# A block of constant matmuls at the start and a new written order of the engines, in a one-core transformer kernel

### What is the reference?

```python
# x: (8, 512, 256) float32; every batch element goes through the four layers
x = x + attn_a(layernorm(x))   # 16 heads; each query sees 44 keys: the 41 nearest, and those 96, 128, 384 back
x = x + ffn(layernorm(x))      # sigmoid encoder, router, 8 experts (top 2), sigmoid, decoder, layernorm
x = x + attn_b(layernorm(x))   # 16 heads, full causal softmax attention
x = x + ffn(layernorm(x))      # the same weights again

def attn_a(x):
    q, k, v = split(x @ w_qkv)
    scores = einsum('bhtd,bhtjd->bhtj', q, k[idx] * (1 + scale_embed)) * scale + pos_bias
    return einsum('bhtj,bhtjd->bhtd', softmax(scores), v[idx]) * if_gain @ w_out
```

### What was edited?

Once the block of ones is in place, PE multiplies it 28 times by itself, repeated to 512 columns, into bank 7, ahead of its waits for the constants. Nothing reads the results. The written orders of all five queues are replaced, with one length corrected: 0.9 to 0.87 us for PE's part of three out of four product sets. The orders hold the same phases. The kinds of instructions are otherwise the same.

```diff
@@ local_phases
-        p.put(("prod", q), ("DVE", ...), ("PE", 0.9 if r < 3 else 1.3 if g == NG - 1 else 1.1))
+        p.put(("prod", q), ("DVE", ...), ("PE", 0.87 if r < 3 else 1.3 if g == NG - 1 else 1.1))
@@ ORDERS, the first line of DVE and of ACT; the lists of DVE, POOL, PE, ACT and SP differ all along
-        "A0.0x2 S0.0 A0.0x2 S0.0 A0.1x17 A1.0 A0.1x6 A1.0 S0.0 A0.1 S0.0 A0.2x2 A0.6 A1.0x2 A0.2 A0.6 A0.2 A0.4x2 "
+        "A0.0x2 S0.0 A0.0x2 S0.0 A0.1x15 A1.0 A0.1x4 A1.0 A0.1x4 S0.0 A0.1 S0.0 A1.0x2 A0.2x2 A0.6x2 A0.2x2 A0.4x2 "
...
-        "S0.0 A0.0x4 S0.0 A0.0 S0.0x3 A0.1 A0.0 A0.1 A0.0x2 A0.1x4 A1.0 S0.0 A1.0 A0.2x4 A1.0x2 A0.4x10 A0.8 A1.0x2 "
+        "S0.0 A0.0x4 S0.0 A0.1 S0.0 A0.0x3 A0.1 A0.0 S0.0x2 A1.0 A0.1x4 A1.0 A0.2x3 A1.0x4 S0.0 A0.2 A0.4x10 A0.8 "
@@
 BANKS = 8
+EARLY = 28
 SETUP_BANKS = (5, 6)
@@
         @block.tensor
         def _(pe):
+            pe.wait_ge(setup_dve, 1)
+            for _ in range(EARLY):
+                nc.tensor.matmul(bank[7][:], ones_b[:], ones_b[:].unsqueeze(1).broadcast_to([P, 4, P]), start=True,
+                                 stop=True)
+
             pe.wait_ge(pack_a_loaded, 16)
             pe.wait_ge(setup_pool, 10)
```

More of the change, by code:

```diff
@@ L170, in local_phases @@
             needs.append(("prod", USED_BY[q], "PE"))
-        p.put(("prod", q), ("DVE", 0.067 * len(runs(q)) + 0.534 * len(of), *needs), ("PE", 0.9 if r < 3 else 1.3 if g == NG - 1 else 1.1))
+        p.put(("prod", q), ("DVE", 0.067 * len(runs(q)) + 0.534 * len(of), *needs), ("PE", 0.87 if r < 3 else 1.3 if g == NG - 1 else 1.1))
         if r == 3:
```

### What did one profiled run look like?

One profiled execution on the slowest core, in us unless ns is written; L12 is line 12 of the kernel. 1 busy time (PEld: TensorE's weight loads), 2 busy tenths in 40 slices (PEclk: granted clock), 3 DMA queues, 4 the chain that ended last, 5 costly groups with the idle time before them and its releaser, 6 DMA issues.

```text
span 1647.1 us, 29575 instructions
## 1 busy us (share of the span) xinstructions
PE 1531.2 (93%) x11156; PEld 936.3 (57%) x11171; DVE 1261.9 (77%) x3077; ACT 805.7 (49%) x1546; POOL 142.1 (9%) x160
## 2 busy tenths in 40 slices
PE   5689999999899989999899999999999999898988
PEld 2274575456654567554765557555565556556556
DVE  7959866997679866898677986879785996854834
ACT  4043545527355454545446273553536455364555
POOL 1010110000101020010200002000110101000000
PEclk9899999999999999999999999999999999899999
DMA  9140360004500163002710046000540015304000
GB/s 328 31 168 14 113 212 1 5 13 176 172 2 17 40 229 81 4 1 79 242 44 2 16 147 202 2 17 1 217 131 3 15 56 191 91 2 135 22 2 27
DMA packets 50715, 133.93 MB, mean 81 GB/s; under 512 B 6320, under 2 KB 22640, under 8 KB 46096
## 3 DMA queue, kind: packets, MB, share of 16 engines
q1 hardware_dynamic: 50576, 132.03, 24.6%
HBM read 80.86 MB, written 46.04 MB: 77 GB/s over the span
## 4 chain that ended last, share of the span: by engine, by line
PE 64%; DVE 24%; DMA 4%; issue 3%; ACT 2%; POOL 2%; SPq 0%; DVEq 0%; POOLq 0%; ACTq 0%
PE bank L1806 25%; DVE arena_AB L1573 11%; PE bank L2082 6%; PE bank L1895 6%; PE bank L2095 6%; PE bank L1967 3%; PE bank L1915 3%; PE bank L2002 3%; PE bank L1979 3%; DVE bank L1624 2%; PE bank L1832 2%; DMA arena_AB<-band 2%; POOL rstd_F L1190 1%; PE bank L1935 1%; DVE stats_F L1478 1%
## 5 line engine op out<-in xcount | busy, mean ns | idle before, releaser
L1573 DVE TENSOR_TENSOR arena_AB<-qT,kT 128x2048 f32<-128x2048 f32 (+3 forms) x240 | 398.2, 1714 | 6.6 <-ACT kT L1267 3.9
L1624 DVE CUSTOM_DVE_ANT_0 bank<-bank,causal_b 128x512 f32<-128x512 f32 (+3 forms) x512 | 234.4, 522 | 49.0 <-PE bank L1967 48.2
L1895 PE MATMUL bank<-arena_AB,slot_w 128*32 128x512 f32 x1408 | 194.0, 614 | 21.6 <-DVE arena_AB L1573 21.3
L1339 ACT ACTIVATE arena_AB<-bank 128x512 f32<-128x512 f32 (+1 forms) x352 | 170.2, 577 | 78.3 <-PE bank L1983 78.0
L1374 ACT ACTIVATE arena_F<-bank,kept 128x512 f32<-128x512 f32 (+1 forms) x256 | 155.4, 680 | 26.2 <-PE bank L1806 25.1
L2095 PE MATMUL bank<-kept,arena_F 128*128 128x256 f32 x512 | 121.3, 382 | 1.8 <-issue 0.9
L1806 PE MATMUL bank<-cont_hi,by_cont 128*128 128x512 f32 (+3 forms) x289 | 122.0, 426 | 1.0 <-DVE cont_lo L1704 0.9
L1806 PE MATMUL bank<-arena_F,kept 128*128 128x512 f32 (+1 forms) x272 | 119.2, 576 | 2.1 <-DVE arena_F L1723 1.9
L1190 POOL TENSOR_TENSOR rstd_F<-var_eps_F,minus_half 128x4 f32<-128x4 f32 (+1 forms) x34 | 43.8, 1287 | 885.9 <-DVE var_eps_F L1489 885.9
L2082 PE MATMUL bank<-arena_F,kept 128*64 128x512 f32 (+1 forms) x512 | 116.3, 587 | 0.4 <-ACT arena_F L1374 0.2
L1806 PE MATMUL bank<-cont_lo,by_cont 128*128 128x512 f32 (+3 forms) x289 | 109.2, 381 | 0.0
(11 more groups left out here) (243 smaller groups left out, 2723.0 us busy)
## 6 DMA issues: line engine op xcount, KB each, us to landing
arena_AB<-band SPq DMA_DIRECT2D x32, 1344.0 KB, 7.4
arena_AB<-stacks SPq DMA_DIRECT2D x64, 384.0 KB
stacks<-qT SPq DMA_DIRECT2D x48, 256.0 KB, 2.9
band<-arena_AB SPq DMA_DIRECT2D x32, 328.0 KB, 4.2
stacks<-xnT SPq DMA_DIRECT2D x32, 256.0 KB, 2.6
band<-kT SPq DMA_DIRECT2D x4, 1352.0 KB, 20.2
stacks<-xn SPq DMA_DIRECT2D x16, 256.0 KB, 3.2
v<-V SPq DMA_DIRECT2D x8, 306.0 KB
```

The source lines that it names most:

```text
L1339: nc.scalar.activation(p_T[n % RS][:, cols[0]:cols[-1] + 1, 0:w], ps[:, 0:len(cols) * w].rearrange("p (c q) -> p c q", c=len(cols)), ACT.E ...
L1573: ins = nc.vector.tensor_tensor(prod[SET_AT[i]][:, col:col + c, :], qT[:, hf, :].unsqueeze(1).broadcast_to([P, c, T]), k, ALU.mult)
L1624: ins = nc.vector.tensor_tensor_reduce(out=s, in0=s, in1=causal[:, (TT - 1 - i) * P:T], scale=-1.0, scalar=BIG, op0=ALU.add, op1=ALU.min, ...
L1895: ins = nc.tensor.matmul(ps[HS * col:HS * (col + 1), :], slot_w[:, slot(n), :], prod[SET_AT[i]][:, col, :], start=r == 0, stop=False, skip ...
```

### How fast was the old version?

| What | Value |
|---|---|
| median of 3 runs | 1649.36 us |
| the profiled execution, own time | 1649.2 us |
| its span | 1647.1 us |
| PE busy (matmul) | 1531.2 us, 93% |
| DVE busy | 1261.9 us, 77% |
| ACT busy | 805.7 us, 49% |
| POOL busy | 142.1 us, 9% |
| mean granted TensorE clock | 0.981 |
| chain that ended last: PE, DVE, DMA | 64%, 24%, 4% |

### What happened to the run time?

The edit hardly moved the run time (-0.39%).

| What | Before | After |
|---|---|---|
| median of 7 runs each | 1649.15 us | 1642.49 us |
| lowest to highest | 1644.37 to 1650.89 us | 1639.84 to 1645.60 us |
| ratio, 95% interval | | 0.9961, 0.9949 to 0.9972 |
| span of the profiled execution | 1647.1 us | 1643.6 us |
| mean granted clock | 0.981 | 0.981 |

What follows compares the result with a forecast made beforehand. The prediction took one chain through PE's projections to DVE's products to bound the start, and the order of all engines as the larger term. 2.2 us less from the start and 1.5 from the orders gave 1645.7 us, range 1638 to 1653.

Steps and rivals of the forecast that it cites:

- 2.2 us less from the start: At the start: 1.8 us from projections at the later pace plus at most 0.40 us from faster transposes.
- 1.5 us less from the orders: Order of all engines: filling the 41 to 123 us stretch a little better gains 1.5 us, some 5 us either way.
- The block of 28 matmuls would end before the transposes: At the start: 28 matmuls take 11.9 us at low clock, 6.4 at high; PE was free from about 1 to 9.8.
- The projections behind them would save 1.8 us: In the starting chain: twelve projection matmuls at the later 0.46 us pace take about 3.0 us, saving 1.8 us.
- What is saved at the start would move the end: What the projections save moves DVE's products ahead; the start's sum was 2.2 us less.
- DVE works without a break for 20.68 us: From the start of its products at 18.71 us, DVE was said to run without idling for 20.68 us.
- The room: From 41 to 123 us PE was busy 61.58 of 82 us, leaving about 20 us for a new order to fill.
- The rival: Packed stages: PE waits for DVE or a transfer, 8 us lost against 2.2 won; slower by over 0.2%: 0.18.

### Why was the prediction right in direction and where its steps missed?

The main cause of the gain is the order of four neighbouring phases, two on GpSimd and two on DVE, at one hand-over near 1385 to 1420 us. In the old order GpSimd did the closing power of a feed-forward stage (F12, behind the causal attention B5) first and only then the far-key products of the last two tiles of the last local attention (A7). These then ran beside DVE's close of F12, whose eight instructions took 5.29 us in place of 3.36; DVE's copies for A7's last tile waited behind the close, and PE waited 2.38 us for the copies. Behind that wait the granted clock was 0.71 from 1400 to 1405 us, with the swaps 1.00; a later fall to 0.50, near 1410 us, stands in both. With only those neighbours swapped in the old kernel it took 1643.68 against 1648.44 us, ratio 0.9968 (0.9956 to 0.9979); the whole change measured 0.9961 (0.9949 to 0.9972). The two ends agree: with the new order only from 1200 us on the ratio was 0.9969 (0.9953 to 0.9984), with the new order only up to there it was 0.9995 (0.9980 to 1.0009).

All eight traces part at the same place. The time from the end of B5's last addition, near 1311 us, to that of A7's, near 1403 us:

| Order at the hand-over | Kernels | us |
|---|---|---|
| old | before; block alone; new order up to 1200 us only | 94.0; 93.6; 94.9 |
| new | after; without the block; new order from 1200 us only; gap at the start filled | 91.1; 91.3; 89.7; 89.6 |
| old with the swaps | two swaps | 90.0 |

Behind that point the old and new orders need about the same time, 241.4 to 242.5 us and 241.5 to 243.5 us. Ahead of it, B5's last addition ended at 1308.3 to 1313.1 us with the old order there and at 1310.6 to 1313.7 us with the new one. The wait of 2.38 or 2.39 us and the low clock right behind it are in the three kernels of the first row and in no other.

The prediction said 1645.7 us, 2.2 us less from the start and 1.5 us less from the orders, with some 5 us either way. The time was 1642.49 us, inside the range of 1638 to 1653 us, but the gain was 6.7 us by the medians and not 3.7. Point by point:

- The block of 28 matmuls would end before the transposes and let them run at full clock. Right: it ran from 1.23 to 9.81 us, and the eight transposes took 1.06 us in place of 1.94.
- The projections behind them would save 1.8 us. This step failed in the profiled execution: PE idled 1.76 us between transposes and projections, the clock fell to 0.50, and the first product started 0.63 us earlier, not 2.2 us. With the block alone on the old orders the clock stayed high over a gap of 1.72 us and the first product was 2.33 us earlier. So the size was right where the clock held: of the four kernels with the block and an open gap, one lost it in its profiled execution.
- What is saved at the start would move the end. The runs neither show nor exclude it: with the block alone the total was 0.9993 (0.9980 to 1.0006), about 1.2 us less, and the 2.2 us lie in that interval. The traces don't agree either: with the block alone the lead fell from 2.3 us at the first product to 1.5 us at 100 us and 0.4 us at 206 us; with the block, the old order up to 1200 us and the new one behind, it was 2.2 us at the first product, 2.2 us at 100 us and 2.6 us at 206 us. With seven more constant matmuls in the gap the first product came another 1.42 us sooner than in the changed kernel; the total, 0.9963 (0.9947 to 0.9979), is too uncertain to show whether that reached the end. "DVE works without a break for 20.68 us" was true and said nothing of the 8.7 us that DVE idles before 100 us, waiting for PE.
- The orders would give 1.5 us. This term was mis-sized: without the block, and all else changed, the ratio was 0.9965 (0.9951 to 0.9978), about 5.8 us.
- The room was placed in the stretch from 41 to 123 us, where PE is busy for 61.58 of 82 us. That was wrong: after the change it was busy for 61.29 us there, at a clock of 0.85 in place of 0.90. The gain came from a hand-over some 1300 us later that the prediction did not look at.
- The rival, half a us lost in each of 16 stages, 1655 us, did not happen: with the new order up to 1200 us alone the ratio was 0.9995 (0.9980 to 1.0009), no loss and no gain that the interval shows.

That the time fell in the range was partly luck. The allowance of 5 us either way covered a term for the orders that was about four times too small and placed elsewhere; the start, worth about 1 us in place of 2.2 by the middle of its interval, offset a little of that miss. The trace before could have shown the place. In the chain that ended last, near 1390 us, DVE's close stands with these pieces:

```profile
1390.82 2.80 DVE arena_F L1736 x4
...
1394.31 1.75 DVE x_third L1741 x3
```

Of the fifteen full closes in that trace this one alone was slow: the durations of its eight instructions add up to 5.7 us, those of the fourteen others to 3.8 or 3.9 us each.

The Trainium skill, "SBUF — State Buffer", section "Who interferes with whom", states that a DVE instruction with two inputs in SBUF contends with a GpSimd instruction that reads SBUF. The trace agrees: L1736 reads two tensors in SBUF and took 2.87 us for four beside GpSimd's products, 1.65 us without them. What the longer close costs is shown only together with the new places of the phases, as no run changed one without the other.

What stays open: which of the two swaps matters, and what the changed bank plan adds. The traces show 2.3 to 5.3 us between the old and the new order at the hand-over, while the medians give 4.8 us for the swaps and 6.7 us for the whole change; whether anything beyond the hand-over adds to it is not shown. Nor is it shown how much of the head start reaches the end.

### What carries over to other kernels?

When a written order is changed as a whole, cut old and new orders together at one point and time both halves; then undo single neighbours where PE's busy time times its clock differs most. Look for the one instance of a repeated phase that takes longer than its fellows: here one of fifteen, slow beside another engine's work, marked the place of the gain. A saving of 2 us at the start can't be read from totals whose intervals are 4 us wide, nor from single traces that differ by 5 us at 1300 us.

### What did the runs show of the hardware?

- DVE's instruction with three inputs on 128x256 float32 (L1736), two of them whole tensors, took 2.87 us for four beside GpSimd's products and 1.65 us alone; GpSimd's product took 0.73 us beside them and 0.62 us alone.
- Behind an idle gap of 1.72 to 1.77 us after the first transposes the granted clock fell to 0.50 in one profiled execution and stayed at 1.00 in three (first product at 18.08 us against 16.38, 16.43 and 16.52 us). That the gap caused the fall is not shown.
- Behind PE's wait of 2.38 or 2.39 us at the hand-over the granted clock fell in all three traces that have the wait, and it stayed at 1.00 up to 1400 us in the five that don't. In the kernel before, twelve matmuls (L1844, L1806) took 4.27 us behind the wait, against 2.56 us with the swaps.
